# Attention groups in another order, and the down weights rounded beside the first gate stage

## The chip, the cores and the metric

The kernel runs on all 8 cores of one Trainium2 chip. Each core takes two of 16 sequences; nothing is exchanged. The time is that of the slowest core, in microseconds of device time. TensorE is called PE, VectorE DVE, ScalarE ACT, GpSimd POOL and SyncE SP.

## What is computed

```python
# x: (16, 2048, 1024)
x = layernorm(x + attn(x))
x = layernorm(x + ffn(x))

# attn: 16 heads of 64; each query sees the 128 keys before it
local  = softmax(q @ k.T / 8, masked to 0 < distance <= 128) @ v
pooled = x.reshape(B, 64, 32, D).mean(axis=2)        # 64 latent tokens
remote = softmax(rq @ rk.T / 8, chunks before the query's) @ rv @ rout_w
gate   = sigmoid(local @ gl_w + remote @ gr_w)
out    = (gate * local + (1 - gate) * remote) @ out_w

# ffn: inner size 4096, every linear layer quantised
wq = clip(round(w / mean|w|), -1, 1)                 # -1, 0 or 1
xq = round(x * 127 / max|x| of the row)
ffn = bitlinear(silu(bitlinear(x, w_gate)) * bitlinear(x, w_up), w_down)
...
```

## The kernel before

**Two phases.** Attention goes over 16 units `u` of 256 tokens, the feed-forward phase over 8 tiles `i` of 512 tokens. Between them lies an array in HBM, `y1d`. Each engine has its own program, a function that issues its instructions in a fixed order; semaphores alone tie them together. An engine that waits holds up all that its program lists behind.

**Attention.** A unit has eight groups `j`; step `s = 8 v + j` handles four heads of 128 queries. Each step has fixed work: PE computes scores (lines 512 to 519), DVE masks them and takes the row maximum (`v_max`, L864, L867), ACT takes the exponential (`a_exp`, L1362, result `P`), PE transposes it (L529), ACT copies that to `PT` (`a_pt`, L1370), POOL selects the valid part (`g_sel`, L1569, L1571), PE multiplies by the values (L547), DVE normalises (`v_nrm`, L878, L886). PE's scores of the next step wait for the exponential of this one. Between these, the table `FILL` names the other work of a group: `q`, `k`, `v` in four parts each for the next unit (PE L452, L452, L463), `rq` (L474), `rkv` (L486, L490), `x` (transposes of the input, L439), and of the unit before `at`, `lpv` (attention over the latents), `r` (L602, remote output, copied by DVE to `hr`, L978), `lt` (L556), `g` (gate, L614, L615), `o` (output, L624, L627). The table also gives every part one of four PSUM banks in turn: a part waits until the part four places ahead in the table has been read out. So the key part that comes first after the gate parts waits for the tanh of gate part 0 (`a_th`, L1404).

In group 4 ACT does `a_pt`, `a_exp`, `a_lexp` (L1385), then the four `a_th`. POOL computes `d = local - remote` for them (`g_diff`, L1544), and DVE mixes with tanh and `d` (`v_mix`, L988 and L991): two mixes in group 4, one each in groups 5 and 6.

**The weights.** All 96 chunks of 128 x 1024 feed-forward weights (64 gate and up, 32 down) are read twice during attention. In steps 0 to 47 DVE and ACT sum absolute values (`v_p1` L1022, `a_p1` L1412) for the mean. From step 52 on each chunk is loaded again by SP to `slab`, multiplied on POOL (`g_p2`, L1554), turned to -1, 0, 1 as fp8 on ACT (`a_p2`, L1419) and stored to `tape8` in HBM (`a_tape`, L1425). `p2_chunks(s)` says which chunks belong to a step:

```python
lo = max(0, 4 * (s - P2_0) // 3) if s >= P2_0 else 0
```

**Feed-forward.** For tile `i`, `t_gate_up` has 32 steps `c` of 16 matmuls (L748) against weights from `tape8` by a ring of four 1 MB slots; ACT computes silu (L1498, `sg`), DVE the product `inner` (L1199), and every fourth step a maximum over four steps (L1225, 3.69 us). PE's step `c` needs the silu of step `c - 2`. The down matmuls (L797) of a tile come after the gate stage of the next tile, so the down weights are first read in the second gate stage. In the first gate stage, DVE and POOL also normalise the rows of the next tile: statistics at steps 7, 13, 19, 25 (`v_y_piece`), POOL's reciprocal root behind each (`g_y_rstd`, L1608, L1610). The rounded `inner` of a tile lies in `q2`, which is first written in the second gate stage.

Of the kernel before, what the change touches and what calls it, by code (L numbers as in the profile page):

```python
# [22 lines left out]
QG = T // 128  # L23
# [169 lines left out]
def build_program():  # L193
# [124 lines left out]
    def sync_attention(e):  # L318
# [9 lines left out]
        for v in range(0, NU + 2):  # L328
            for j in range(8):
# [18 lines left out]
        assert n == 2 * NCH  # L348
# [5 lines left out]
    def s_ring(e, n):  # L354
# [9 lines left out]
        kind, i, sg = RINGSEQ[n]  # L364
        off = (sg if kind == "gu" else 8 + sg) * 4096
# [1295 lines left out]
```

## Time and profile before

| | |
|---|---|
| three timed runs | 2458.67 us median, 2389.76 to 2530.65 |
| profiled execution | 2387.58 us; slowest core's span 2386.0, cores 2368.1 to 2386.0 |
| PE, DVE, ACT, POOL busy | 90%, 71%, 32%, 19% of the span |
| first scores, last output matmul of attention, first gate matmul | about 75, 940 and 994 us |
| chain that ended last | PE 71%, DVE 7%, ACT 5%, DMA 5% |

The busy share of PE is a mean over stages, so below the stages are read one by one: two units of attention and the first gate stage. In the feed-forward phase it is near 100%; in attention PE waits in small pieces. The chain that ended last, followed back from the end, says only that PE is on it nearly all the time. Which wait ends last in attention has to be read from the timelines of one unit.

### The profile page before, as it was taken

How to read it: one execution, taken by the hardware profiler on the slowest of the kernel's cores; microseconds unless marked ns; L12 is line 12 of the kernel's file. 1: busy time of each engine (PE TensorE's matmuls, PEld its weight loads, DVE VectorE, ACT ScalarE, POOL GpSimd, SP SyncE). 2: the span in 40 equal slices, each digit the busy share in tenths (PEclk: the TensorE clock that was granted, in tenths of full speed). 3: DMA queues.
4: the chain of work that ended last, by engine and by line, in shares of the span. 5: the costliest groups of instructions: out<-in, count | busy, mean ns of one | idle time of the engine just before them, and what ended most of it. 6: DMA issues, size and time to landing. Idle time of an engine off the chain costs nothing.

```text
span 2386.0 us, 42432 instructions; the slowest of 8 cores (2368.1 to 2386.0 us)
## 1 busy us (share of the span) xinstructions
PE 2139.2 (90%) x13474; PEld 1151.5 (48%) x13474; DVE 1684.6 (71%) x2862; ACT 758.6 (32%) x1474; POOL 448.2 (19%) x576
## 2 busy tenths in 40 slices
PE   3788888989999965498999999999999999999997
PEld 2456655656666642144444444444444444444443
DVE  3778787877877784466885875875866866828864
ACT  1466665666667661121210210211201201201100
POOL 1033332555555561000000000000000000000001
PEclk9899999999999987699999999999999999999998
DMA  9866665455666542322243332332332332322312
GB/s 286 219 195 203 196 213 185 139 182 169 192 191 194 190 154 102 144 92 106 89 163 121 132 133 97 126 140 106 133 135 98 141 140 89 124 73 105 124 71 106
DMA packets 91685, 345.76 MB, mean 145 GB/s; under 512 B 10704, under 2 KB 23376, under 8 KB 77136
## 3 DMA queue, kind: packets, MB, share of 16 engines
q1 hardware_dynamic: 63504, 285.83, 35.0%
q10 hardware_dynamic: 23040, 46.15, 5.1%
q0 software_dynamic: 4928, 11.08, 2.9%
q8 instruction: 117, 1.92, 0.3%
q14 instruction: 96, 0.79, 0.1%
HBM read 291.18 MB, written 62.91 MB: 148 GB/s over the span
## 4 chain that ended last, share of the span: by engine, by line
PE 71%; DVE 7%; ACT 5%; issue 5%; DVEq 5%; DMA 5%; ACTq 1%; POOL 0%; SPq 0%; POOLq 0%
PE ps L748 32%; PE ps L797 19%; PE ps L452 6%; PE ps L627 4%; DMA slab<-tff 2%; PE ps L463 2%; ACT P L1362 2%; DVEq L990 1%; DVE pm L1225 1%; DVEq L866 1%; PE ps L529 1%; DVEq L1226 1%; ACT qT L1351 1%; PE ps L547 1%; PE ps L474 1%
## 5 line engine op out<-in xcount | busy, mean ns | idle before, releaser
L748 PE MATMUL ps<-xqT,ring 128*128 128x512 bf16 x4096 | 895.6, 380 | 9.2 <-DVE inner L1199 7.8
L748 PEld LDWEIGHTS ps<-xqT,ring 128*128 128x128 fp8e4 x4096 | 399.7, 98 | 491.2 <-issue 20.1
L1498 ACT ACTIVATE sg<-ps,mcols 128x512 f32<-128x512 f32 x256 | 175.9, 687 | 1061.4 <-PE ps L748 995.4
L797 PE MATMUL ps<-ring,q 128*128 128x512 fp8e4 x2048 | 445.4, 379 | 1.6 <-ACT xqT L1480 1.6
L797 PEld LDWEIGHTS ps<-ring,q 128*128 128x128 bf16 x2048 | 200.0, 98 | 241.4 <-issue 4.3
L1199 DVE TENSOR_TENSOR inner<-sg,ps 128x512 f32<-128x512 f32 x256 | 175.3, 685 | 183.2 <-PE ps L748 181.2
L1225 DVE TENSOR_REDUCE pm<-inner 128x512 f32<-128x2048 f32 x56 | 206.3, 3685 | 2.7 <-DVE inner L1199 2.4
L1362 ACT ACTIVATE P<-ps,nmax 128x128 bf16<-128x128 f32 x512 | 146.2, 374 | 146.4 <-DVE nmax L867 146.0
L1174 DVE TENSOR_TENSOR qt<-inner,sxbc 128x512 f32<-128x512 f32 x256 | 175.5, 686 | 3.8
L452 PE MATMUL ps<-xhT,wk 128*128 128x256 bf16 x1024 | 137.5, 297 | 39.2 <-ACT th L1404 33.7
L1184 DVE TENSOR_SCALAR q<-qt 128x512 bf16<-128x512 f32 x256 | 107.8, 421 | 89.1 <-PE ps L797 89.0
L1608 POOL TENSOR_TENSOR ors<-omv,cols 128x1 f32<-128x1 f32 x32 | 13.1, 410 | 790.4 <-DVE omv L1283 790.4
L1569 POOL TENSOR_SCALAR_AFFINE_SELECT PTm<-PT 128x512 bf16<-128x512 bf16 x120 | 78.7, 656 | 366.6 <-ACT PT L1370 366.4
L452 PEld LDWEIGHTS ps<-xhT,wk 128*128 128x128 bf16 x1024 | 106.8, 106 | 66.2 <-issue 46.5
L627 PE MATMUL ps<-wo,mixT 128*128 128x512 bf16 x512 | 125.3, 389 | 7.3 <-DVE mixT L991 7.1
L452 PE MATMUL ps<-xhT,wq 128*128 128x256 bf16 x1024 | 125.8, 282 | 3.1 <-DVE vT L905 1.8
L463 PE MATMUL ps<-wv,xhT 128*128 128x512 bf16 x512 | 119.5, 383 | 9.9 <-DVE wv L845 9.4
L1608 POOL TENSOR_TENSOR yrs<-ymv,cols 128x1 f32<-128x1 f32 x32 | 7.0, 219 | 594.8 <-DVE ymv L1125 594.8
L1554 POOL TENSOR_SCALAR slab<-slab,mcols 128x1024 f32<-128x1024 f32 x96 | 110.9, 1160 | 16.4 <-DMA slab<-tff 16.1
L452 PEld LDWEIGHTS ps<-xhT,wq 128*128 128x128 bf16 x1024 | 101.1, 101 | 20.3 <-issue 3.7
L1419 ACT ACTIVATE slab<-slab,cols 128x1024 fp8e4<-128x1024 f32 x96 | 109.9, 1179 | 0.0
L1370 ACT ACTIVATE PT<-ps 128x512 bf16<-128x512 bf16 x128 | 76.7, 599 | 86.4 <-PE ps L529 85.6
(151 smaller groups left out, 2490.2 us busy)
## 6 DMA issues: line engine op xcount, KB each, us to landing
slab<-tff SPq DMA_DIRECT2D x192, 512.0 KB, 5.4
ring<-tape SPq DMA_DIRECT2D x96, 1024.0 KB, 4.7
res<-xin SPq DMA_DIRECT2D x32, 512.0 KB, 5.2
y1d<-res SPq DMA_DIRECT2D x32, 512.0 KB, 6.3
ys<-y1d SPq DMA_DIRECT2D x32, 512.0 KB, 7.0
y1nd<-ys ACTq DMA_DIRECT2D x32, 512.0 KB, 2.9
yb<-y1nd SPq DMA_DIRECT2D x32, 512.0 KB, 6.8
yout<-yb ACTq DMA_DIRECT2D x32, 512.0 KB, 2.7
```

Source lines behind the costliest of these rows:

```text
L452: mm = e.matmul(pf(bk, j * 256, (j + 1) * 256), w[:, (och * 8 + k) * 128:(och * 8 + k + 1) * 128], xh(u, k), start=(k == 0), stop=(k == 7))
L463: mm = e.matmul(pf(bk), xh(u, k, g * 128, (g + 1) * 128), A("wv")[:, k * 1024 + h * 512:k * 1024 + (h + 1) * 512], start=(k == 0), stop=(k ...
L627: mm = e.matmul(pf(bk), A("mixT")[:, c * 256 + g * 128:c * 256 + (g + 1) * 128], A("wo")[:, c * 1024 + h * 512:c * 1024 + (h + 1) * 512], ...
L748: mm = e.matmul(pf(bs + og % 4), seg[:, ((og % 8) * 8 + k) * 128:((og % 8) * 8 + k + 1) * 128], A("xqT")[:, (i % 2) * 4096 + k * 512:(i % ...
L797: mm = e.matmul(pf(bk + t), A("q2")[:, kk * 512 + t * 128:kk * 512 + (t + 1) * 128], seg[:, (kk % 16) * 512:(kk % 16 + 1) * 512], start=(k ...
L1174: e.tensor_tensor(A("qt")[:, (c % 2) * 512:(c % 2 + 1) * 512], A("inner")[:, c * 512:(c + 1) * 512], A("sxbc"), ALU.mult).then_inc(sm["v_q ...
L1199: e.tensor_tensor(A("inner")[:, c * 512:(c + 1) * 512], A("sg")[:, (c % 2) * 512:(c % 2 + 1) * 512], pf(bank_s(i) + (2 * c + 1) % 4), ALU. ...
L1225: e.tensor_reduce(A("pm"), src, AX.X, ALU.max, apply_absolute_value=True)
L1362: op = e.activation(A("P")[:, o:o + 128], pf(n // 2, n % 2 * 128, n % 2 * 128 + 128), AF.Exp, bias=A("nmax")[:, (s % 2) * 4 + n:(s % 2) * ...
L1419: e.activation(A("slab8")[:, (k % 4) * 1024:(k % 4 + 1) * 1024], A("slab")[:, (k % 4) * 1024:(k % 4 + 1) * 1024], AF.Sign, bias=A("cols")[ ...
L1498: e.activation(A("sg")[:, (c % 2) * 512:(c % 2 + 1) * 512], pf(bank_s(i) + (2 * c) % 4), AF.Silu, scale=A("mcols")[:, 0:1]).then_inc(sm["a ...
L1554: e.tensor_scalar(w, w, A("mcols")[:, mcol:mcol + 1], MAGIC, ALU.mult, ALU.add).then_inc(sm["g_p2"], 1)
```

## The change

It has three parts. `FILL` and the programs of PE, DVE and ACT put `lpv` ahead of the query parts of group 1, all of query parts 1 to 3 in group 1, and each key and value part one group earlier. In group 4 ACT does the four tanh ahead of the exponential, and in group 1 the copy of `lpv`. And `p2_chunks` covers only the 64 gate and up chunks, over the same 72 steps; the 32 down chunks are loaded by ACT's queue, multiplied by POOL and signed by ACT during the first gate stage, one a step, in four slots that lie in the part of `q2` from rounding 12 on.

```diff
...
+NGU = 64
...
-        [("q", 1, 1), ("q", 2, 1), ("lpv", 0, -1)],
-        [("q", 3, 1), ("r", 0, -1), ("r", 1, -1), ("r", 2, -1), ("r", 3, -1), ("rkv", 0, 0)],
-        [("lt", 1, -1), ("ls", 0, 0), ("rq", 0, 1), ("k", 0, 1)],
...
+        [("lpv", 0, -1), ("q", 1, 1), ("q", 2, 1), ("q", 3, 1)],
+        [("r", 0, -1), ("r", 1, -1), ("r", 2, -1), ("r", 3, -1), ("rkv", 0, 0), ("k", 0, 1)],
+        [("lt", 1, -1), ("ls", 0, 0), ("rq", 0, 1), ("k", 1, 1)],
...
-    lo = max(0, 4 * (s - P2_0) // 3) if s >= P2_0 else 0
-    hi = max(0, 4 * (s - P2_0 + 1) // 3) if s >= P2_0 else 0
-    return range(min(lo, NCH), min(hi, NCH))
+    lo = 8 * (s - P2_0) // 9 if s >= P2_0 else 0
+    hi = 8 * (s - P2_0 + 1) // 9 if s >= P2_0 else 0
+    return range(min(lo, NGU), min(hi, NGU))
...
+        if kind == "dn" and i == 0 and sg == 0:
+            for r in range(4):
+                e.wait_ge(sm["tw%d" % r], NCH // 4 * 16)
...
+        if n == 12:
+            for r in range(4):
+                e.wait_ge(sm["tw%d" % r], NCH // 4 * 16)
...
+                if j == 1 and old:
+                    a_lpv(e, v - 1)
+                if j == 4 and old:
+                    for i in range(4):
+                        a_th(e, v - 1, i)
                 if 0 <= s < NS:
                     a_exp(e, s)
...
+    def a_down_p2(e, k):
+
+        r = k % 4
+        e.wait_ge(sm["g_p2"], k + 1)
+        e.wait_ge(sm["tw%d" % r], (k // 4) * 16)
+        e.activation(A("dslab8")[:, r * 1024:(r + 1) * 1024], A("dslab")[:, r * 1024:(r + 1) * 1024],
+                     AF.Sign, bias=A("cols")[:, 2:3], saturate=False).then_inc(sm["a_p2"], 1)
+        e.wait_ge(sm["a_p2"], k + 1)
+        e.dma_start(out=tape8[:, k * 512:(k + 1) * 512],
+                    in_=dslab8w[:, r * 512:(r + 1) * 512]).then_inc(sm["tw%d" % r], 16)
+        if k + 4 < NCH:
+            a_down_load(e, k + 4)
+
     def a_gate_up(e, i):
         for c in range(32):
             n = 32 * i + c
+            if i == 0 and c >= 1:
+                a_down_p2(e, NGU + c - 1)
...
+        e.wait_ge(sm["y1_st1"], NU * 16)
+        for k in range(NGU, NGU + 4):
+            a_down_load(e, k)
...
+        for c in range(32):
+            g_down_p2(e, NGU + c)
+            if c % 6 == 1 and 7 <= c < 7 + 6 * QG:
+                g_y_rstd(e, 1, c // 6 - 1)
```

PE in groups 1 and 2 of a unit, before. L452 are query parts (16 matmuls each), L590 is `lpv`, L519, L529 and L547 the scores, transposes and values of a step, L602, L486 and L490 `r` and `rkv`:

```order
L452 MATMUL ps<-xhT,wq 128x256 x32
L590 MATMUL ps<-lattnT,rvbd 128x256 x2
L519 MATMUL ps<-kT,qT 128x128 x4
L529 MATMUL ps<-ident,P 128x128 x4
L547 MATMUL ps<-vT,PTm 128x65 x8
L452 MATMUL ps<-xhT,wq 128x256 x16
L602 MATMUL ps<-latoT,wrout 128x256 x16
L486 MATMUL ps<-wrv,poolT 128x256 x8
L490 MATMUL ps<-poolT,wrk 128x8 x16
L519 MATMUL ps<-kT,qT 128x128 x4
```

and now (line numbers are 7 higher; L459 with `wk` is key part 0):

```order
L597 MATMUL ps<-lattnT,rvbd 128x256 x2
L459 MATMUL ps<-xhT,wq 128x256 x48
L526 MATMUL ps<-kT,qT 128x128 x4
L536 MATMUL ps<-ident,P 128x128 x4
L554 MATMUL ps<-vT,PTm 128x65 x8
L609 MATMUL ps<-latoT,wrout 128x256 x16
L493 MATMUL ps<-wrv,poolT 128x256 x8
L497 MATMUL ps<-poolT,wrk 128x8 x16
L459 MATMUL ps<-xhT,wk 128x256 x16
L526 MATMUL ps<-kT,qT 128x128 x4
```

The third query part stands in group 1, `r` is first in group 2, and a key part closes group 2. ACT in group 4, before:

```order
L1370 ACTIVATE PT<-ps 128x512
L1362 ACTIVATE P<-ps,nmax 128x128 x4
L1385 ACTIVATE lp<-lsm 128x512
L1404 ACTIVATE th<-ps 128x512 x4
L1419 ACTIVATE slab_97<-slab,cols 128x1024
L1425 DMA tape<-slab_97 128x512 x2
```

and now:

```order
L1377 ACTIVATE PT<-ps 128x512
L1411 ACTIVATE th<-ps 128x512 x4
L1369 ACTIVATE P<-ps,nmax 128x128 x4
L1392 ACTIVATE lp<-lsm 128x512
L1426 ACTIVATE slab_97<-slab,cols 128x1024
L1432 DMA tape<-slab_97 128x512
```

The tanh stand between PT and the exponential, and one conversion instead of one or two follows. ACT at the start of the first gate stage, before:

```order
L1480 ACTIVATE xqT<-ps 128x8x128
L1498 ACTIVATE sg<-ps,mcols 128x512 x10
L1485 DMA y1nd<-ys 128x1024
L1498 ACTIVATE sg<-ps,mcols 128x512 x4
L1480 ACTIVATE xqT<-ps 128x8x128
```

and now:

```order
L1483 ACTIVATE xqT<-ps 128x8x128
L1496 DMA dslab<-tff 128x1024 x4
L1520 ACTIVATE sg<-ps,mcols 128x512
L1504 ACTIVATE dslab_123<-dslab,cols 128x1024
L1507 DMA tape<-dslab_123 128x512
L1496 DMA dslab<-tff 128x1024
L1520 ACTIVATE sg<-ps,mcols 128x512
L1504 ACTIVATE dslab_123<-dslab,cols 128x1024
L1507 DMA tape<-dslab_123 128x512
L1496 DMA dslab<-tff 128x1024
```

Between two silu now stand a conversion, a store and a load. POOL in the same stage, now; before, it had only the reciprocal roots there:

```order
L1635 TENSOR_TENSOR yrs<-ymv,cols 128x1
L1637 TENSOR_TENSOR yrs<-yrs,cols 128x1
L1655 TENSOR_SCALAR dslab<-dslab,mcols 128x1024 x8
L1635 TENSOR_TENSOR yrs<-ymv,cols 128x1
L1637 TENSOR_TENSOR yrs<-yrs,cols 128x1
L1655 TENSOR_SCALAR dslab<-dslab,mcols 128x1024 x6
L1635 TENSOR_TENSOR yrs<-ymv,cols 128x1
L1637 TENSOR_TENSOR yrs<-yrs,cols 128x1
```

Eight conversions stand ahead of the first reciprocal root of the second tile, and the ninth behind it.

## Rows read from the trace of the kernel before

**Rows 1.** Stretch, length, PE, PEld, DVE, ACT, POOL busy, clock, DMA share, GB/s.

```profile
206.50:261.90 55.40, 48.79 (x432) 32.63 (x432) 43.72 (x88) 36.02 (x84) 17.57 (x24) 0.94 0.66 206
...
582.00:633.00 51.00, 47.24 (x448) 32.29 (x448) 40.40 (x84) 34.84 (x72) 28.12 (x32) 0.97 0.61 195
...
1020.00:1080.00 60.00, 60.00 (x292) 27.68 (x291) 43.60 (x52) 13.60 (x20) 2.21 (x6) 1.00 0.26 97
```

**Rows 2.** PE's waits in one earlier unit, then in one later unit: total, times, longest.

```profile
PE ps L452 <- ACT th L1404: 2.8, 1, 2.8
PE ps L602 <- ACT qT L1351: 2.1, 1, 2.1
PE ps L512 <- ACT P L1362: 1.2, 1, 1.2
...
PE ps L452 <- ACT th L1404: 2.3, 1, 2.3
PE ps L602 <- ACT qT L1351: 0.8, 1, 0.8
```

**Rows 3.** Timeline of PE: start, length, line, count, idle before; first an earlier unit.

```profile
303.77 0.60 PE L602 MATMUL ps<-latoT,wrout 128*128 128x256 bf16 x4 [2.15 <-ACT qT L1351]
...
605.74 0.23 PE L517 MATMUL ps<-kT,qT 64*128 64x128 bf16 x2
...
612.50 0.23 PE L517 MATMUL ps<-kT,qT 64*128 64x128 bf16 x2
...
613.32 3.65 PE L452 MATMUL ps<-xhT,wq 128*128 128x256 bf16 x32
...
617.12 0.23 PE L517 MATMUL ps<-kT,qT 64*128 64x128 bf16 x2
...
623.71 0.23 PE L517 MATMUL ps<-kT,qT 64*128 64x128 bf16 x2
...
629.00 0.39 PE L512 MATMUL ps<-kT,qT 64*128 64x256 bf16 x4
...
633.94 5.32 PE L452 MATMUL ps<-xhT,wk 128*128 128x256 bf16 x32 [2.25 <-ACT th L1404]
...
639.19 0.39 PE L512 MATMUL ps<-kT,qT 64*128 64x256 bf16 x4
...
644.46 0.39 PE L512 MATMUL ps<-kT,qT 64*128 64x256 bf16 x4
...
649.56 0.40 PE L512 MATMUL ps<-kT,qT 64*128 64x256 bf16 x4 [0.68 <-ACT P L1362]
```

**Rows 4.** Timeline of ACT, group 4 of the later unit.

```profile
630.15 0.60 ACT L1370 ACTIVATE PT<-ps 128x512 bf16<-128x512 bf16 x1 [0.25 <-issue]
...
632.99 2.07 ACT L1404 ACTIVATE th<-ps 128x512 bf16<-128x512 f32 x4
```

**Rows 5.** Timelines of DVE (two units) and of POOL.

```profile
317.06 1.49 DVE L988 SCALAR_TENSOR_TENSOR d<-th,d 128x512 f32<-128x512 bf16 x1 [2.42 <-POOL d L1544]
...
619.59 0.42 DVE L886 TENSOR_TENSOR localQ<-ps,rr 128x256 bf16<-128x256 f32 x1
...
633.70 1.23 DVE L988 SCALAR_TENSOR_TENSOR d<-th,d 128x512 f32<-128x512 bf16 x1 [1.81 <-ACT th L1404]
...
632.13 5.38 POOL L1544 TENSOR_TENSOR d<-localT,hr 128x512 f32<-128x512 bf16 x4
```

**Rows 6.** The page's groups of the conversion, POOL and ACT.

```profile
L1554 POOL TENSOR_SCALAR slab<-slab,mcols 128x1024 f32<-128x1024 f32 x96 | 110.9, 1160 | 16.4 <-DMA slab<-tff 16.1
...
L1419 ACT ACTIVATE slab<-slab,cols 128x1024 fp8e4<-128x1024 f32 x96 | 109.9, 1179 | 0.0
```

**Rows 7.** Timeline of PE, last full unit.

```profile
894.60 0.61 PE L512 MATMUL ps<-kT,qT 64*128 64x256 bf16 x4 [9.03 <-ACT P L1362]
```

**Rows 8.** The slab loads' line: min, median, max to landing.

```profile
DMA to landing us min/median/max: 3.2/5.4/35.6
```

**Rows 9.** Timelines of POOL and of ACT in the first gate stage.

```profile
1031.60 0.19 POOL L1608 TENSOR_TENSOR yrs<-ymv,cols 128x1 f32<-128x1 f32 x1 [44.77 <-DVE ymv L1125]
...
1029.76 0.69 ACT L1498 ACTIVATE sg<-ps,mcols 128x512 f32<-128x512 f32 x1 [2.77 <-PE ps L748]
```

More of the change, by code:

```diff
@@ L247, in build_program @@
     sb["stage"] = nc.alloc_sbuf_tensor_at("stage", [128, 8192], F32, offset=where["P"])
+    sb["dslab"] = nc.alloc_sbuf_tensor_at("dslab", [128, 4096], F32, offset=where["q2"] + 12288)
+    sb["dslab8"] = nc.alloc_sbuf_tensor_at("dslab8", [128, 4096], FP8, offset=where["q2"] + 28672)
     slab8w = sb["slab8"].bitcast(BF16).ap()
+    dslab8w = sb["dslab8"].bitcast(BF16).ap()
     ring8w = sb["ring8"].bitcast(BF16).ap()
@@ L667, in tensor_attention @@
                         t_qk(e, "q", v + 1, 2)
-                    if old:
-                        t_lpv(e, v - 1)
+                        t_qk(e, "q", v + 1, 3)
                 if j == 2:
-                    if new:
-                        t_qk(e, "q", v + 1, 3)
                     if old:
@@ L677, in tensor_attention @@
                         t_rkv(e, v)
+                    if new:
+                        t_qk(e, "k", v + 1, 0)
                 if j == 3:
@@ L690, in tensor_attention @@
                     if new:
-                        t_qk(e, "k", v + 1, 1)
                         t_qk(e, "k", v + 1, 2)
+                        t_qk(e, "k", v + 1, 3)
                 if j == 5:
-                    if new:
-                        t_qk(e, "k", v + 1, 3)
                     if v + 2 < NU:
@@ L700, in tensor_attention @@
                         t_v(e, v + 1, 0)
+                        t_v(e, v + 1, 1)
                 if j == 6 and new:
-                    t_v(e, v + 1, 1)
                     t_v(e, v + 1, 2)
+                    t_v(e, v + 1, 3)
                 if j == 7:
-                    if new:
-                        t_v(e, v + 1, 3)
                     if old:
@@ L1071, in vector_attention @@
                         v_rkv(e, v)
+                    if new:
+                        v_k(e, v + 1, 0)
                 if j == 3:
@@ L1085, in vector_attention @@
                     if new:
-                        v_k(e, v + 1, 2)
+                        v_k(e, v + 1, 3)
                 if j == 5:
-                    if new:
-                        v_k(e, v + 1, 3)
                     if v == -1:
@@ L1105, in vector_attention @@
                         v_lp(e, v)
-                    if new:
-                        v_v(e, v + 1, 3)
                     if old:
@@ L1444, in scalar_attention @@
                         a_at(e, v - 1)
-                if j == 1:
-                    if new:
-                        a_q(e, v + 1, 1)
-                        a_q(e, v + 1, 2)
-                    if old:
-                        a_lpv(e, v - 1)
-                if j == 2 and new:
-                    a_q(e, v + 1, 3)
+                if j == 1 and new:
+                    for i in range(1, 4):
+                        a_q(e, v + 1, i)
                 if j == 3 and old:
                     a_lt(e, v - 1, 1)
-                if j == 4:
-                    if now:
-                        a_lexp(e, v)
-                    if old:
-                        for i in range(4):
-                            a_th(e, v - 1, i)
+                if j == 4 and now:
+                    a_lexp(e, v)
                 if j == 5 and v + 2 < NU:
@@ L1490, in a_out_store, with a_down_load @@
             sm["out_st%d" % t], 16)
+    def a_down_load(e, k):
+        e.dma_start(out=A("dslab")[:, (k % 4) * 1024:(k % 4 + 1) * 1024],
+                    in_=hv["tff"][:, k * 1024:(k + 1) * 1024]).then_inc(sm["ch%d" % (k % 4)], 16)
+    def a_down_p2(e, k):
[9 more added lines that the diff above has]
+            a_down_load(e, k + 4)
     def a_gate_up(e, i):
@@ L1621, in g_out_rstd, with g_down_p2 @@
         g_rstd(e, A("ors")[:, t:t + 1], A("omv")[:, 2 * t + 1:2 * t + 2]).then_inc(sm["g_oa"], 1)
+    def g_down_p2(e, k):
+        n = NCH + k
+        w = A("dslab")[:, (k % 4) * 1024:(k % 4 + 1) * 1024]
+        e.wait_ge(sm["ch%d" % (k % 4)], (n // 4 + 1) * 16)
+        e.tensor_scalar(w, w, A("mcols")[:, 6:7], MAGIC, ALU.mult, ALU.add).then_inc(sm["g_p2"], 1)
     def gpsimd_ffn(e):
@@ L1625, in gpsimd_ffn @@
             g_y_rstd(e, 0, t)
-        for i in range(NTILE):
+        for c in range(32):
+            g_down_p2(e, NGU + c)
+            if c % 6 == 1 and 7 <= c < 7 + 6 * QG:
+                g_y_rstd(e, 1, c // 6 - 1)
+        for i in range(1, NTILE):
             if i >= 2:
```

25 lines of the change are left out of this document (15 added, 10 removed), and 8 rows, old and new, of the table FILL.

## The prediction, made before the kernel ran

> **What bounds the kernel now.** I read the busy time by stage first. In a 60 us window of the first gate stage TensorE (PE) is busy for all 60 us [rows 1]; it stays so to the end. Attention is the other stage: one unit (256 tokens, eight groups numbered 0 to 7 here) takes about 55 us in the first third and 51 later, with PE busy 48.8 and 47.2 us of it at a granted clock a little under 1 [rows 1]. The change touches no PE work, so it can pay only where PE waits or runs at its lower clock level in attention, and it can lose in the first gate stage, where nothing is idle.
>
> The waits of PE within one unit of each kind [rows 2]: the key matmuls of group 4 wait 2.8 or 2.3 us for ScalarE's (ACT) tanh, the rout matmuls of group 2 wait 2.1 or 0.8 us for the last query copy, the scores 1.2 us for an exponential. After the tanh wait PE is on the 1.2 GHz level: 32 key matmuls take 5.32 us where 32 query matmuls take 3.65 [rows 3]. So that wait costs 2.3 + 1.7 = 4.0 us, in 14 such units. That is on offer. What decides is what stands just behind it.
>
> **Tanh ahead of the exponential (group 4).** In the unit whose group 4 starts at 629.00, PE ends the gate matmuls at 633.94 - 2.25 = 631.7 [rows 3], but ACT first does the exponential, which waits for VectorE (DVE), then lp; the tanh begins at 632.99. Put ahead, the first tanh can follow PT, which ends at 630.75 [rows 4], as soon as its gate matmuls are done, and PE's next key matmul starts at about 631.6. PE's 2.3 us are gone. But DVE's first mix also needs d from GpSimd (POOL): that block begins at 632.13 and takes 5.38 us for four, so the first is done at 633.5; the mix starts at 633.70 now. It gains 0.2 us. In the earlier units it waits for POOL already, 2.42 us [rows 5], and gains nothing. Behind the mixes on DVE stands the row maximum of group 5, behind that its exponential, and behind that the scores of group 6. In later units DVE loses a further wait of some 0.75 us for a key matmul between the mixes, since that part now comes one group earlier, and those scores move from 644.46 [rows 3] to about 643.2. In earlier units they don't move.
>
> **Query parts 1 to 3 together in group 1, key and value parts one group earlier.** From one group's start to the next [rows 3], less the waits and the clock, PE's work in groups 0 to 7 is 6.8, 4.6, 5.8, 5.3, 6.1, 5.3, 4.4 and 7.1 us (the next unit starts 51.0 us after this one, at 656.7). After it is 6.8, 6.4, 5.8, 5.3, 6.1, 5.3, 4.4, 5.4: group 1 gets a query part (16 matmuls, 1.8 us), group 7 gives a value part. Group 1 can bear it, since DVE has least work there. The last query copy is ready about 2 us before rout asks for it, so that wait goes. One comes in its place: rout now stands first in group 2, and the rkv matmuls need DVE's first hr copy, which stands behind maximum and norm of the same group. The norm ends at 620.0, 2.9 us after the group's start [rows 3, 5], the copy takes 0.7, PE is there after 2.6: 1.0 us, and much the same in earlier units.
>
> **Following PE and DVE round a unit** gives these starts. Later unit: group 4 at 629.0, group 5 635.1, group 6 643.2, group 7 647.9 (649.56 before), group 0 653.3 (656.7), group 1 660.1, group 2 666.5, group 3 673.1, group 4 678.4, where a period of 51.4 gives 680.4. So 2.0 us less per unit. PE's waits in it are 0.5 and 1.4 for key copies (the value parts stand four banks behind them), 1.2 for the exponential before group 6, 0.4, 1.0 for hr. Each is below the 2.15 us wait after which four rout matmuls took only 0.60 us [rows 3], so I take the clock as full. Earlier unit: the chain ACT copy, POOL select, d, mix stays, held up by ACT's and DVE's sums of absolutes; what arrives is the earlier end of group 2, about 1.1 us.
>
> **A third fewer chunks beside attention.** 32 chunks of 1.16 us on POOL and 1.18 on ACT leave it [rows 6]. Both engines have idle time, so I book nothing except in the last full unit: POOL waits there for a slab transfer just ahead of its select, d and mix come late, and PE is idle 9.03 us [rows 7]. With one chunk instead of two there, 2 us go. Bounds: 0, and 9.
>
> **What the first gate stage gets.** 32 times a load of 0.5 MB (5.4 us to landing [rows 8]), POOL 1.16, ACT 1.18, a store. ACT then needs 0.69 for silu, 1.18, and about 0.8 to issue two transfers: 2.7 us of each 3.46 us step. Loads run three steps ahead, 10.4 us. So it is covered, except where POOL's queue is blocked. POOL does chunk 8 behind the rstd for the second tile's first rows, and that cannot start before 1031.60 [rows 9], because DVE's statistics stand behind its maximum over four chunks. Chunk 8 ends on POOL at 1033.6, on ACT at 1034.9, and the silu behind it starts at 1035.6; it starts at 1029.76 now [rows 9]. PE asks for that bank 1.5 steps after silu could start, at 1034.95, and gets it at 1036.3: 1.3 us. The third such place (chunk 20) falls on a maximum too, say 1.5 us; the other two don't. So 3 us more, between 0 and 12 (all four places at 3 us). In the second gate stage the 13th rounding waits for stores that ended tens of us before. ACT's wait for the y1 stores is met before the rows for the first tile are read.
>
> DVE and POOL get in each other's way: four d take 5.38 us [rows 5], and DVE idles at the mix. The Trainium skill, "SBUF — State Buffer", section "Who interferes with whom", says that a GpSimd instruction that reads SBUF and a DVE instruction with two SBUF inputs, or in a two-port mode, exclude each other for their whole length. By that rule each of some 19 such DVE instructions in this stage could be held for one new chunk, by that page 19 x 1.16 = 22 us of DVE time, of the 30 us that it has idle there, so the sum would stay.
>
> **The sum.** The profiled execution took 2387.58 us, its slowest core 2386.0. Earlier units 6 x 1.1 = 6.6, later ones 9 x 2.0 = 18, last full unit 2, stage +3: 2387.6 - 23.6 = 2364 us. The timed runs have a median of 2458.67 and begin at 2389.76; the profiled execution is like the fastest, so my figure is for an execution like it, and a median may stand above. 2%, 48 us, is about what a measurement of this kernel can tell from no change.
>
> **Rivals.**
> (A) PE-bound: DVE's chain has more slack than I give it, so tanh wait, its clock loss and the rout wait go whole with nothing late behind. 14 x (2.4 + 1.7) = 57 and 14 x 0.5 = 7 of rout, less 3: 2327 us. For it: the waits are named for ACT. Against: the mixes are late in both kinds of unit [rows 5].
> (B) The clock: my new waits in groups 5 and 6 stand close together (0.5, 1.4, 1.2; up to 2.4 at once in earlier units). If the clock falls there as it does after 2.25 us [rows 3], 1.7 us come back in 15 units, 25 us: 2389 us, no change.
> (C) Slower: the stage becomes bound by its loads. Four slots give four steps, 13.8 us, for load, POOL, ACT and issue (3.2 us beside the load). From a landing time of 10.6 us on, each round is longer than PE's. Landings range from 3.2 to 35.6 us [rows 8], and ring and row loads go on beside. At 20 us a round takes 23.2: 8 x 9.4 = 75 us, 2439 us. Against: the median of 5.4 was had under heavier traffic than the stage has now.
> (D) The output matmuls of group 7 now stand 1.8 us sooner behind the last mix, which beside POOL can end late: 1 us in half the units, inside my range.
>
> **Chances.** Main case 0.5 (2342 to 2378), A 0.2, B 0.22, C 0.08. To hold 8 in 10, with the unknown costs and some room for a median above the profiled execution: 2325 to 2425. Faster by over 2% (below 2340): A and a little of the main case, 0.22. Slower by over 2%: 0.06. Within: 0.72.
>
> **What would show it.** Right: unit period 49 to 50 us late and 54 early; key matmuls wait for tanh under 1.5 us; rkv waits for hr about 1 us; group 6's scores wait 1 to 2.5 us for P; two gaps of about 1.5 us in the first gate stage, ACT idle for dslab on POOL. Wrong: a period of 46 to 47 (A); 0.97 on the clock, with slow value matmuls (B); POOL waiting for dslab transfers (C).

## The result and the profile after

The changed kernel takes 2382.92 us in the median of 7 runs (2379.22 to 2481.54), the kernel before 2424.65 in the median of 7 (2389.76 to 2530.65). Those medians hold runs in which one die ran at a lower clock; without them the ratio is 0.9968 with a 95% interval of 0.9957 to 0.9979, a gain of about 8 us where 23.6 were forecast. The profiled execution of the changed kernel took 2391.75 us; its cores 0 and 1 lost some 12 us late in the feed-forward phase, which the other six did not, so I read the stages as medians of the eight cores.

| us, median of 8 cores | before | after |
|---|---|---|
| first tanh of attention | 149.6 | 153.4 |
| unit period, units 1 to 5 | 54.75 | 54.00 |
| unit period, units 6 to 13 | 51.39 | 50.05 |
| last two units | 81.9 | 82.0 |
| last output matmul ends | 935.9 | 923.8 |
| from there to the first gate matmul | 52.2 | 54.9 |
| first gate stage | 120.5 | 129.1 |
| all that follows | 1271.2 | 1271.2 |

A unit period runs from a unit's first tanh to the next one's. Attention gained 12 us and the first gate stage gave 8.6 of them back.

The stretches of [rows 1], core 0 of the kernel after: stretch, length, busy time of PE, PEld, DVE, ACT, POOL, clock, DMA share, GB/s.

```profile
206.50:261.90 55.40, 49.30 (x446) 32.82 (x447) 43.26 (x89) 38.34 (x89) 19.23 (x25) 0.97 0.72 203
582.00:633.00 51.00, 46.10 (x449) 31.48 (x448) 40.91 (x85) 31.20 (x66) 25.68 (x30) 1.00 0.52 143
1020.00:1080.00 60.00, 56.81 (x273) 25.71 (x272) 44.63 (x50) 31.24 (x36) 19.27 (x19) 0.97 0.85 269
```

The clock of the later unit is 1.00 where it was 0.97. The gate stage, where PE was busy for 60 of 60 us, is no longer full.

One later unit of core 0, 620.90 to 670.72, the timeline of PE that answers to [rows 2] and [rows 3]: the starts of its groups, and every wait.

```profile
620.90 0.39 PE L519 MATMUL ps<-kT,qT 64*128 64x256 bf16 x4
627.01 0.39 PE L519 MATMUL ps<-kT,qT 64*128 64x256 bf16 x4
631.96 1.89 PE L470 MATMUL ps<-wv,xhT 128*128 128x512 bf16 x8 [1.20 <-DVE kT L900]
634.68 0.40 PE L519 MATMUL ps<-kT,qT 64*128 64x256 bf16 x4 [0.83 <-ACT P L1369]
639.26 0.39 PE L519 MATMUL ps<-kT,qT 64*128 64x256 bf16 x4
...
644.77 0.39 PE L519 MATMUL ps<-kT,qT 64*128 64x256 bf16 x4
...
651.53 0.39 PE L519 MATMUL ps<-kT,qT 64*128 64x256 bf16 x4
...
652.94 0.38 PE L597 MATMUL ps<-lattnT,rvbd 128*128 128x256 bf16 x2 [0.45 <-ACT lattnT L1398]
...
658.50 0.39 PE L519 MATMUL ps<-kT,qT 64*128 64x256 bf16 x4
...
662.32 1.03 PE L493 MATMUL ps<-wrv,poolT 128*128 128x256 bf16 x8 [1.11 <-DVE hr L983]
...
665.43 0.39 PE L519 MATMUL ps<-kT,qT 64*128 64x256 bf16 x4
...
670.72 0.39 PE L519 MATMUL ps<-kT,qT 64*128 64x256 bf16 x4
```

Waits for tanh (2.3) and the query copy (0.8) have gone. Four others stand there, together 3.6 us. In the kernel before, the unit from 605.74 on had 4.1 us: beside those two, 0.68 for an exponential [rows 3] and 0.35 for POOL's selection:

```profile
650.63 0.40 PE L547 MATMUL ps<-vT,PTm 128*128 128x65 bf16 x8 [0.35 <-POOL PTm L1571]
```

So the waits shrank by 0.5 us, and the 32 key matmuls run at the full clock now, 3.66 us for 5.32 [rows 3].

What feeds it in group 4 (to [rows 4] and [rows 5]), timelines of ACT, then POOL, then DVE:

```profile
622.45 2.06 ACT L1411 ACTIVATE th<-ps 128x512 bf16<-128x512 f32 x4
```

```profile
622.56 0.63 POOL L1596 TENSOR_SCALAR_AFFINE_SELECT PTm<-PT 128x512 bf16<-128x512 bf16 x1 [2.96 <-ACT PT L1377]
...
623.75 5.39 POOL L1571 TENSOR_TENSOR d<-localT,hr 128x512 f32<-128x512 bf16 x4
```

```profile
625.07 1.49 DVE L993 SCALAR_TENSOR_TENSOR d<-th,d 128x512 f32<-128x512 bf16 x1 [1.29 <-POOL d L1571]
```

Tanh is early now (1.55 us after the group's start, 3.99 before), but DVE's first mix still waits 1.29 us for d. POOL was idle for 2.96 us just ahead of this, then selected first.

The last full unit (to [rows 7]), timeline of PE:

```profile
863.65 0.40 PE L519 MATMUL ps<-kT,qT 64*128 64x256 bf16 x4 [2.18 <-ACT P L1369]
...
869.07 0.61 PE L519 MATMUL ps<-kT,qT 64*128 64x256 bf16 x4 [2.40 <-ACT P L1369]
...
877.16 0.61 PE L519 MATMUL ps<-kT,qT 64*128 64x256 bf16 x4 [6.50 <-ACT P L1369]
```

The first gate stage (to [rows 8] and [rows 9]). The page's line of the new loads, with the median time to landing at its end:

```profile
dslab<-tff ACTq DMA_DIRECT2D x32, 512.0 KB, 7.1
```

The timelines of POOL, of ACT, and of PE with all its gaps up to 1070:

```profile
1014.54 0.19 POOL L1635 TENSOR_TENSOR yrs<-ymv,cols 128x1 f32<-128x1 f32 x1 [11.65 <-DVE ymv L1129]
1015.41 4.83 POOL L1655 TENSOR_SCALAR dslab<-dslab,mcols 128x1024 f32<-128x1024 f32 x4
```

```profile
1016.68 1.15 ACT L1504 ACTIVATE dslab<-dslab,cols 128x1024 fp8e4<-128x1024 f32 x1 [6.75 <-POOL dslab L1655]
...
1018.88 0.69 ACT L1520 ACTIVATE sg<-ps,mcols 128x512 f32<-128x512 f32 x1 [1.05 <-issue]
```

```profile
1019.71 7.07 PE L753 MATMUL ps<-xqT,ring 128*128 128x512 bf16 x32 [1.99 <-ACT sg L1520]
1047.13 1.89 PE L753 MATMUL ps<-xqT,ring 128*128 128x512 bf16 x8 [0.91 <-DVE inner L1206]
1049.32 0.61 PE L735 MATMUL ps<-ident,xqTM 128*128 128x128 bf16 x8 [0.31 <-DVE xqTM L1154]
1065.71 4.52 PE L753 MATMUL ps<-xqT,ring 128*128 128x512 bf16 x13 [1.97 <-ACT sg L1520]
```

POOL stands 11.65 us on a root whose input isn't there, with landed chunks queued behind it (four run off in one block of 4.83 us). ACT stands 6.75 us for the first of them with a silu queued behind, and PE loses 1.99 us for the silu's bank. The same comes again at 1060 to 1066, and there PE is on its 1.2 GHz level behind the wait: 13 matmuls take 4.52 us, where 8 take 1.89 at 1047.13.

### The profile page after: what moved, and what is told of

Read it like the earlier page. It is cut to its first block, busy times and chain, and to the rows that moved or that the text cites. A ratio compares the mean times of both kernels' runs of the same rounds, so it can differ in the third digit from the quotient of the medians.

```text
span 2390.2 us, 42409 instructions; the slowest of 8 cores (2370.2 to 2390.2 us)
## 1 busy us (share of the span) xinstructions
PE 2146.8 (90%) x13474; PEld 1144.7 (48%) x13474; DVE 1682.4 (70%) x2862; ACT 764.1 (32%) x1474; POOL 452.9 (19%) x576
## 4 chain that ended last, share of the span: by engine, by line
PE 71%; DVE 9%; DVEq 6%; issue 5%; DMA 4%; ACT 2%; POOL 1%; SPq 1%; ACTq 0%; POOLq 0%
PE ps L753 31%; PE ps L802 19%; PE ps L459 6%; PE ps L634 5%; PE ps L470 2%; DMA slab<-tff 2%; DVEq L995 2%; DVE pm L1232 2%; DVE d L993 1%; DVEq L871 1%; PE ps L609 1%; PE ps L481 1%; PE ps L536 1%; PE ps L519 1%; PE ps L554 1%
## 5 line engine op out<-in xcount | busy, mean ns | idle before, releaser
L802 PE MATMUL ps<-ring,q 128*128 128x512 fp8e4 x2048 | 458.3, 387 | 1.6 <-ACT xqT L1483 1.6
L470 PE MATMUL ps<-wv,xhT 128*128 128x512 bf16 x512 | 124.5, 394 | 20.2 <-DVE kT L900 15.4
L459 PE MATMUL ps<-xhT,wk 128*128 128x256 bf16 x1024 | 121.5, 275 | 15.5 <-DVE kT L900 6.3
L459 PE MATMUL ps<-xhT,wq 128*128 128x256 bf16 x1024 | 122.0, 280 | 5.7 <-DVE vT L910 4.3
L459 PEld LDWEIGHTS ps<-xhT,wk 128*128 128x128 bf16 x1024 | 99.3, 99 | 32.7 <-issue 20.1
L459 PEld LDWEIGHTS ps<-xhT,wq 128*128 128x128 bf16 x1024 | 101.4, 100 | 24.6 <-issue 7.1
L869 DVE COPY_PREDICATED ps<-newer,ps 128x256 f32<-128x256 uint8 x256 | 96.7, 422 | 5.5 <-issue 0.5
L872 DVE TENSOR_REDUCE nmax<-ps 128x4 f32<-128x512 f32 x128 | 88.5, 691 | 9.8 <-issue 0.4
```

Source lines behind the costliest of these rows:

```text
L459: mm = e.matmul(pf(bk, j * 256, (j + 1) * 256), w[:, (och * 8 + k) * 128:(och * 8 + k + 1) * 128], xh(u, k), start=(k == 0), stop=(k == 7))
L470: mm = e.matmul(pf(bk), xh(u, k, g * 128, (g + 1) * 128), A("wv")[:, k * 1024 + h * 512:k * 1024 + (h + 1) * 512], start=(k == 0), stop=(k ...
L802: mm = e.matmul(pf(bk + t), A("q2")[:, kk * 512 + t * 128:kk * 512 + (t + 1) * 128], seg[:, (kk % 16) * 512:(kk % 16 + 1) * 512], start=(k ...
L869: e.copy_predicated(sc[:, hh, 0], A("newer").unsqueeze(1).to_broadcast([128, 2, 128]), sc[:, hh, 1])
```

## The experiments

Fourteen kernels, each timed beside the kernel before. The ratio is to that kernel, with its 95% interval; all periods and stages are medians of eight cores in the profiled execution.

**The two halves of the change, and tanh alone.** The new order with its tanh, all 96 chunks staying beside the attention; the down weights moved, with the old order; and in the kernel before only this:

```diff
+                if j == 4 and old:
+                    for i in range(4):
+                        a_th(e, v - 1, i)
                 if 0 <= s < NS:
                     a_exp(e, s)
@@ and out of its old place, behind a_lexp @@
-                    if old:
-                        for i in range(4):
-                            a_th(e, v - 1, i)
```

order_only: 

> The new group order and tanh first, all 96 chunks converted beside attention as before. Theory 1 (the order gives the gain in attention, the moved down weights only cost): unit periods as in the changed kernel, about 54.1 us early and 50.1 to 50.4 late, first gate stage back at 120.5 us; about 17 us under the kernel before, ratio 0.993. Theory 2 (a good part of the gain in later units came from the 32 chunks that left them): later period 50.8 or more, ratio 0.996.

Measured: 0.9987 (0.9976 to 0.9997). Early period 54.21, later 51.81.

down_only: 

> Only the down weights moved, groups and tanh in the old order. Theory 1: unit periods as before (54.8 early, 51.4 late, within 0.3), first gate stage 129 us, so 8 to 9 us slower, ratio 1.0035. Theory 2: later period 50.6 or less, ratio 1.000.

Measured: 0.9989 (0.9980 to 0.9998). Early 55.14, later 50.35, last two units 79.7, stage 127.8.

tanh_only: 

> The kernel before with nothing but the four tanh ahead of the exponential in group 4. Theory 1 (d from GpSimd and the mixes behind it set the end of group 5): PE's wait for tanh shrinks from 2.3 to 2.8 us to about 1 or none, but scores of group 6 move by under 1 us, the query-copy wait of group 2 stays; periods fall by 0.3 to 0.8 us, 5 to 12 us in all, ratio 0.996. Rival (PE-bound): each unit gets 2.3 us of wait and 1.7 us of clock back, 55 us, ratio 0.977.

Measured: 0.9975 (0.9958 to 0.9992). Early 54.91, later 50.53.

With 96 chunks the new order and the early tanh together make a later unit 0.4 us longer than before, while the tanh alone makes it 0.9 shorter. So the gain of the later units is not the order's. The leaving chunks, for which I booked nothing, give 1.0 us a later unit by themselves.

The tanh's 0.9 us are not waiting time either. PE's waits over seven later units, core 2, say where it went (total, times, longest). The kernel before:

```profile
PE ps L452 <- ACT th L1404: 16.0, 7, 3.0
PE ps L602 <- ACT qT L1351: 9.2, 7, 1.8
PE ps L512 <- ACT P L1362: 5.2, 9, 0.8
```

and with the early tanh alone:

```profile
PE ps L463 <- DVE kT L895: 14.0, 8, 2.8
PE ps L512 <- ACT P L1362: 10.3, 15, 1.0
PE ps L602 <- ACT qT L1351: 9.2, 7, 1.9
PE ps L452 <- ACT th L1404: 1.0, 1, 1.0
```

15 of 16 us of tanh waits went, and 14.0 came for the key copies, which stand behind DVE's mix; all of PE's waits together are 35.8 us before and 36.9 with the early tanh. What the edit gave back is the clock. The same block of 32 key matmuls on core 2, before and with the early tanh:

```profile
626.83 5.32 PE L452 MATMUL ps<-xhT,wk 128*128 128x256 bf16 x32 [2.17 <-ACT th L1404]
```

```profile
623.35 3.66 PE L452 MATMUL ps<-xhT,wk 128*128 128x256 bf16 x32
```

In the kernel before 33 of the 64 such blocks in the later units of the eight cores ran at the lower level; half of 1.7 us is the 0.9 us.

**The first gate stage.** The kernel after, with POOL's roots later in its queue, behind chunks whose turn comes when the statistics are there:

```diff
-            if c % 6 == 1 and 7 <= c < 7 + 6 * QG:
-                g_y_rstd(e, 1, c // 6 - 1)
+            if c in (9, 14, 21, 26):
+                g_y_rstd(e, 1, (9, 14, 21, 26).index(c))
```

root_later: 

> The changed kernel with GpSimd's four reciprocal roots of the second tile behind down chunks 9, 14, 21 and 26 instead of 7, 13, 19 and 25. If the chunk that is queued behind a root is what holds the silu, PE's two gaps of 2.0 us in the first gate stage and the clock loss after the second go, and the stage falls from 129 to 123 or 124 us: 5 us under the changed kernel, ratio to the kernel before 0.994. If the stage's cost is the DMA issues and conversions on ScalarE's queue, or DVE held by GpSimd, it stays at 127 or more.

Measured: 0.9929 (0.9916 to 0.9943). The stage takes 121.0 us, attention is as before this edit (later period 50.05). POOL's queue, timeline of core 0:

```profile
1009.51 0.19 POOL L1635 TENSOR_TENSOR yrs<-ymv,cols 128x1 f32<-128x1 f32 x1 [7.17 <-DVE ymv L1129]
1010.38 1.12 POOL L1655 TENSOR_SCALAR dslab<-dslab,mcols 128x1024 f32<-128x1024 f32 x1
1011.94 1.12 POOL L1655 TENSOR_SCALAR dslab<-dslab,mcols 128x1024 f32<-128x1024 f32 x1 [0.44 <-DMA dslab<-tff]
```

It still stands on the root, for 7.17 us, but only one chunk is ready behind it and the next has just to land. The same loads, roundings and stores run, so of the 8.6 us that the stage had grown, 8.1 were the roots' places in one queue, 0.5 is left for all the rest. PE's two waits of 2 us for a silu are gone. The timed ratios, 0.9968 and 0.9929, agree: 9 us.

**POOL's d ahead of its selection.** In both kinds of unit the mix waits for d, and POOL was idle just before. The theory from here on: d sets groups 4 to 6, once tanh is early.

```diff
+                if j == 4 and old:
+                    g_diff(e, v - 1, 0)
                 if 0 <= s - 2 < NS:
                     g_sel(e, s - 2)
                 if j == 4 and old:
-                    for i in range(4):
+                    for i in range(1, 4):
                         g_diff(e, v - 1, i)
```

both (the kernel after, later roots, this): 

> The kernel after with POOL's roots later (2369.1 us in the profile before this one) and, in group 4 of each unit, POOL's product d of part 0 ahead of its selection work. Theory D (DVE's first mix waits for this product, and groups 4 to 6 follow it): DVE's wait of 1.3 us for d goes, the later units fall from a period of 50.05 to about 48.8 us, and 15 units give 15 to 20 us: about 2352 us, 0.986 of the kernel before. Rival (the selection behind d then comes late for the exponential's consumers, and PE waits for P instead): a period of 49.9 or more, at most 2 us in all, 0.992.

Measured: 0.9837 (0.9818 to 0.9857), early 52.41, later 48.77, stage 120.0.

order_diff (the new order, 96 chunks, this): 

> The new order with all 96 chunks beside the attention (later units' period 51.8 us), with POOL's product d of part 0 ahead of its selection work. Theory D: the wait of the first mix goes and the period falls by over 1 us a later unit, to about 50.6, ratio about 0.992. Rival (what holds these units is DVE's and ACT's own work with the chunks, not d): period 51.5 to 51.8, ratio 0.998.

Measured: 0.9930 (0.9915 to 0.9946), early 52.43, later 50.90.

diff_only (the kernel before, this alone): 

> The kernel before with POOL's product d of part 0 ahead of its selection work and nothing else. Theory D (d binds the mix only where the tanh are early): in the kernel before DVE's mix waits for tanh (8.5 us in seven units) more than for d (3.8), so the gain is 0.3 to 0.5 us a unit at most, 2 to 7 us, ratio 0.997 to 1.0. Rival (d binds there as well): period down by over 1 us, ratio 0.992 or less.

Measured: 0.9989 (0.9978 to 1.0), early 55.17, later 51.28.

tanh_diff (the kernel before, this and the early tanh): 

> The kernel before with both small moves in group 4 (four tanh ahead of the exponential, product d of part 0 ahead of the selection), old order, all 96 chunks beside the attention. Theory D: the two together give more than the sum of each alone (tanh alone gave 0.25%): period 49 to 49.5 us in the later units, 53 in the early ones, 25 to 35 us in all, ratio 0.986 to 0.990. Rival (with 96 chunks DVE, ACT and POOL have no room, so that the wait goes to another place): ratio 0.995 or more.

Measured: 0.9855 (0.9841 to 0.9870), early 53.09, later 48.65.

Alone the two edits give 0.11% and 0.25%, together 1.45%: both feed one instruction, which waits for the later of them. (DVE's waits for d at this mix, over seven later units of core 2, are 3.8 us in the kernel before, 9.3 with the early tanh and 2.2 with both.) Group 4 and 5 with both (the kernel both, core 2), the timeline of POOL, then of DVE:

```profile
606.04 1.15 POOL L1571 TENSOR_TENSOR d<-localT,hr 128x512 f32<-128x512 bf16 x1 [1.06 <-ACT localT L1385]
607.94 0.63 POOL L1596 TENSOR_SCALAR_AFFINE_SELECT PTm<-PT 128x512 bf16<-128x512 bf16 x1 [0.75 <-ACT PT L1377]
...
609.12 4.76 POOL L1571 TENSOR_TENSOR d<-localT,hr 128x512 f32<-128x512 bf16 x3
```

```profile
609.07 0.68 DVE L993 SCALAR_TENSOR_TENSOR d<-th,d 128x512 f32<-128x512 bf16 x1
609.83 1.49 DVE L996 SCALAR_TENSOR_TENSOR mixT<-hr,d 128x512 bf16<-128x512 bf16 x1
```

The first d runs in time that POOL had idle, and the mix waits for nothing. It also starts 0.05 us ahead of POOL's next d (609.07 against 609.12) instead of after it, and takes 0.68 us instead of 1.49; now it is POOL's d that is slow, 4.76 us for three, where the one that ran alone took 1.15. The wait alone (1.3 us) counts none of this.

**What the new order costs.** The old order with everything else:

tanh_down_root (down weights moved, tanh early, later roots): 

> The order of before with the four tanh ahead of the exponential, 64 chunks beside the attention, and POOL's roots later in the first gate stage: the new group order is the only thing missing against the kernel with later roots (2369.1 us). Theory O (the new order costs the later units about as much as it gives the early ones): later period 49.4 to 50.0, early units 54.9, in all 2366 to 2372 us, ratio 0.991 to 0.994. Rival (the new order is what brings the later period to 50.05, tanh and fewer chunks overlap in what they give): period 50.3 or more, 2376 us, ratio 0.996.

Measured: 0.9911 (0.9893 to 0.9928), early 54.63, later 48.86, stage 120.9.

tanh_down_root_diff (with the first d ahead as well): 

> The same with POOL's product d of part 0 ahead of its selection work in group 4. Theory D: with tanh first, DVE's mix waits for d in the old order too (9.3 us in seven units with tanh alone), so the period falls by about 1 us, 12 to 18 us in all against the same kernel without it. Rival (the wait for d is followed by one for the key copies, 14.0 us in seven units with tanh alone): at most 3 us.

Measured: 0.9800 (0.9783 to 0.9817), early 52.79, later 46.93, stage 121.2.

| later period, us | 96 chunks | 64 chunks |
|---|---|---|
| old order, as before | 51.39 | 50.35 |
| old order, early tanh | 50.53 | 48.86 |
| new order, early tanh | 51.81 | 50.05 |
| old order, early tanh, first d ahead | 48.65 | 46.93 |
| new order, early tanh, first d ahead | 50.90 | 48.77 |

Row by row the new order costs a later unit 1.2 to 2.3 us whatever stands beside it; in the early units it gives 0.3 to 0.7 us. I first put the cost down to its own waits, and moved the two that looked movable, on the kernel both:

```diff
@@ rkv_late @@
-        [("r", 0, -1), ("r", 1, -1), ("r", 2, -1), ("r", 3, -1), ("rkv", 0, 0), ("k", 0, 1)],
+        [("r", 0, -1), ("r", 1, -1), ("r", 2, -1), ("r", 3, -1), ("k", 0, 1), ("rkv", 0, 0)],
@@ rkv_lpv_late, in addition @@
-        [("lpv", 0, -1), ("q", 1, 1), ("q", 2, 1), ("q", 3, 1)],
+        [("q", 1, 1), ("q", 2, 1), ("q", 3, 1), ("lpv", 0, -1)],
```

rkv_late: 

> The new order with later roots and POOL's first product first (2351.8 us, later period 48.8 us), with the first key part ahead of the pooled value work in group 2 on PE and DVE. Theory W (the new order costs the later units its own waits: PE 8.1 us in seven units for hr before the pooled work, 3.6 for the mix, 3.2 for the attended latent): the wait for hr goes, later period 47.7 to 48.0, 10 to 14 us in all, ratio about 0.979. Rival (the wait moves on, to the value copies or P of the next groups): period 48.6 or more, at most 3 us.

Measured: 0.9858 (0.9833 to 0.9883), later period 48.79.

rkv_lpv_late: 

> The same, and the latent product behind the three query parts in group 1 instead of ahead of them. Theory W: the 0.45 us wait for the attended latent goes as well, later period about 47.4, 4 to 6 us more than with the later pooled work alone. Rival (ACT's copy of the latent then comes late for the four recall products of group 2): no gain, or 2 to 5 us lost.

Measured: 0.9947 (0.9926 to 0.9967), early 54.18, later 50.47.

Both missed. The wait for hr stands before whatever follows the recall products, as the timeline of PE with rkv_late shows; the fill items share four banks in turn, and any next one needs one that hr empties. Over seven later units of core 2 it is 8.1 us in both kernels.

```profile
646.85 1.91 PE L459 MATMUL ps<-xhT,wk 128*128 128x256 bf16 x16 [1.02 <-DVE hr L983]
```

With the latent product last in group 1, the waits for hr (8.1 to 1.5 us over seven later units of core 2) and for the attended latent (3.2 to none) did go, and the later unit still lost 1.7 us. I put that down to the recall products standing right behind the latent product, but the trace shows another cause. The edit moved the product on PE and left ACT's copy of it (L1405) where it was, ahead of the exponential of group 1. So ACT stands for a product that now comes at the end of the group, the exponential behind it is late, and PE waits for that and falls to its 1.2 GHz level: the 16 recall matmuls take 2.49 us for 1.91. The timeline of ACT, then of PE, core 2 with rkv_lpv_late:

```profile
608.15 0.60 ACT L1405 ACTIVATE latoT<-ps 128x512 bf16<-128x512 f32 x1 [4.83 <-PE ps L597]
608.64 1.13 ACT L1369 ACTIVATE P<-ps,nmax 128x128 bf16<-128x128 f32 x4
```

```profile
609.92 0.23 PE L524 MATMUL ps<-kT,qT 64*128 64x128 bf16 x2 [1.92 <-ACT P L1369]
...
610.75 2.49 PE L609 MATMUL ps<-latoT,wrout 128*128 128x256 bf16 x16
```

So this run does not say what the product's place costs with a copy that moves along. I took each half of the order onto the old one (tanh_down_root_diff). The programs of PE, DVE and ACT follow the table in each of these:

```diff
@@ q_part: groups 1 and 2 @@
-        [("q", 1, 1), ("q", 2, 1), ("lpv", 0, -1)],
-        [("q", 3, 1), ("r", 0, -1), ("r", 1, -1), ("r", 2, -1), ("r", 3, -1), ("rkv", 0, 0)],
+        [("lpv", 0, -1), ("q", 1, 1), ("q", 2, 1), ("q", 3, 1)],
+        [("r", 0, -1), ("r", 1, -1), ("r", 2, -1), ("r", 3, -1), ("rkv", 0, 0)],
@@ kv_part: keys and values one place earlier @@
-        [("q", 3, 1), ("r", 0, -1), ("r", 1, -1), ("r", 2, -1), ("r", 3, -1), ("rkv", 0, 0)],
-        [("lt", 1, -1), ("ls", 0, 0), ("rq", 0, 1), ("k", 0, 1)],
-        [("g", 0, -1), ("g", 1, -1), ("g", 2, -1), ("g", 3, -1), ("k", 1, 1), ("k", 2, 1)],
-        [("k", 3, 1), ("x", 0, 2), ("x", 1, 2), ("v", 0, 1)],
-        [("v", 1, 1), ("v", 2, 1)],
-        [("v", 3, 1), ("o", 0, -1), ("o", 1, -1), ("lt", 0, 0)]]
+        [("q", 3, 1), ("r", 0, -1), ("r", 1, -1), ("r", 2, -1), ("r", 3, -1), ("rkv", 0, 0), ("k", 0, 1)],
+        [("lt", 1, -1), ("ls", 0, 0), ("rq", 0, 1), ("k", 1, 1)],
+        [("g", 0, -1), ("g", 1, -1), ("g", 2, -1), ("g", 3, -1), ("k", 2, 1), ("k", 3, 1)],
+        [("x", 0, 2), ("x", 1, 2), ("v", 0, 1), ("v", 1, 1)],
+        [("v", 2, 1), ("v", 3, 1)],
+        [("o", 0, -1), ("o", 1, -1), ("lt", 0, 0)]]
```

q_part: 

> The old order with tanh first, first product first, moved down weights and later roots (2340.9 us, later period 46.93, early 52.79), with the query half of the new order alone: the latent product first and three query parts in group 1, so that group 2 begins with the recall products; keys and values stand as in the old order. Theory Q (this half costs the later units what the new order does, as the recall products now follow the latent product and their banks with nothing between): later period 48.3 to 48.8, early 52.4 to 52.8, ratio about 0.985. Theory K (the other half costs it): later period 46.9 to 47.3, ratio 0.980.

Measured: 0.9788 (0.9759 to 0.9817), early 52.43, later 47.94.

kv_part: 

> The same base with the key and value half of the new order alone: each key and value part one place earlier, the first key part in group 2 behind the pooled value work, no value part in group 7. Theory Q: later period 46.9 to 47.3, ratio 0.980 or a little less. Theory K (keys and values one place earlier put PE's work ahead of what the groups 5 to 7 wait for, P and the mix): later period 48.0 or more, ratio 0.984 or more.

Measured: 0.9836 (0.9805 to 0.9866), early 53.26, later 47.85.

Neither theory: each half costs a later unit about 1.0 us (46.93 to 47.94 and 47.85), and their sum, 1.9, is the whole (48.77). In the same 357 us of core 2, seven to seven and a half later units, PE's waits are 17.6 us with neither half, 23.6 with the query half and 22.6 with the other. Waits of PE in a unit that the old order does not have, timeline of core 2 with q_part:

```profile
627.88 0.38 PE L597 MATMUL ps<-lattnT,rvbd 128*128 128x256 bf16 x2 [0.45 <-ACT lattnT L1400]
637.17 1.03 PE L493 MATMUL ps<-wrv,poolT 128*128 128x256 bf16 x8 [1.02 <-DVE hr L984]
```

and with kv_part, whose second row is the old order's wait, still there:

```profile
628.97 1.89 PE L634 MATMUL ps<-wo,mixT 128*128 128x512 bf16 x8 [1.00 <-DVE mixT L997]
...
649.10 0.60 PE L609 MATMUL ps<-latoT,wrout 128*128 128x256 bf16 x4 [0.54 <-ACT qT L1359]
```

The query half trades 5.7 us of qT in those seven units for 3.2 of lattnT and 8.1 of hr. The key and value half takes the value part out of group 7, the output matmuls then stand right behind the last mix, and wait 5.1 us for it where they waited for nothing. In the early units q_part gains 0.4 us and kv_part loses 0.5, so it is the query half that helps there, though the two do not add up to the whole, which gains 0.4. By the timed runs q_part equals the old order within the intervals.

## Why the prediction was wrong, point by point

- **Tanh first, and what stands behind it.** As forecast: the tanh wait went, the first mix waits for d (1.29 us), its gain is small, and the clock loss is gone (granted clock 1.00). But "2.3 + 1.7 = 4.0 us, in 14 such units" took the clock term from one unit. In the later units of the kernel before 33 key blocks ran at the lower level and 31 at the full one, all behind waits of 2.15 to 2.96 us; the two rows under the last heading are such a pair. Rival A, 57 us, fell on this, and B too: the waits of up to 1.2 us in the later unit left the clock up.
- **The walk round a later unit.** Against its group 4 it gave 6.1, 14.2, 18.9, 24.3, 31.1, 37.5, 44.1 and 49.4 us for the next eight group starts; the unit above has 6.11, 13.78, 18.36, 23.87, 30.63, 37.60, 44.53 and 49.82. The hr wait was forecast at 1.0 and is 1.11; the 0.45 for lattnT was not foreseen. The sum in the walk was off, too: the waits that it lists, 4.5 us, on its 45.5 us of work make a unit of 50.0 us, not 49.4, and so a gain of 1.4. And **here the step failed**: I wrote that the new order and the early tanh give this, and that "both engines have idle time, so I book nothing" for the chunks. With the chunks in place they lead to 51.81 us, not 49.4, and what brought 50.05 is the chunks' leaving, worth 1.0 to 2.1 us a later unit in the table's five rows. Idle shares of ACT and POOL said nothing about it. My reading, which no run took apart, is that a chunk stands in their queues in front of a select, a d or an exponential for which someone waits. That the period came within 0.7 us of the forecast was luck: the order's loss and the chunks' relief of 1.8 us, neither of them in the sum, hid each other. The median gain was 1.34 us, and of 9 x 2.0 = 18 us some 11 came.
- **Earlier units.** 0.75 us against 1.1: 4 of 6.6 us. Three of the four periods fell by 1.2 to 1.3 us; the last, just ahead of the first chunk, rose from 54.9 to 55.8.
- **Last full unit.** The longest wait there is 6.50 us for 9.03 in [rows 7], but the last two units take 82.0 us for 81.9. With the moved down weights alone they take 79.7, the 2 us booked; with the early tanh alone 84.3, so it is the tanh that took them back (old order with both: 81.3). Why it does so there was not tried; with the first d ahead as well they take 77.8 (the kernel both).
- **First gate stage.** The mechanism, chunks behind POOL's root and the silu behind them on ACT, was right, and shown by moving the roots. The size was off: 8.6 us, not 3. The silu gaps are 1.99 and 1.97 us where I had 1.3 and 1.5; two more places that I had ruled out cost 0.91 and 0.96 for inner; and the lower clock after the later gap cost some 1.5 us: together 7.3 of the 8.6. I had counted one chunk of delay and there were four in the queue. The loads landed in 7.1 us, under the 10.6 of rival C, which did not come. Its sign, POOL waiting for dslab, did (42.9 us in the stage on core 0), but tells nothing: with the later roots it is 50.8 us and the stage is 8.1 us shorter.
- **DVE beside POOL.** The mean ys takes 1.21 us in this stage for 0.81 before, so they do get in each other's way. With the later roots it takes 1.21 as well and the stage 121.0 us: it costs what the prediction said, nothing. By the Trainium skill, "SBUF — State Buffer", section "Who interferes with whom", a GpSimd instruction that reads SBUF and a DVE instruction with two SBUF inputs exclude each other, and the one that is issued first keeps the other waiting for its whole length; the trace agrees, with the DVE mix at 1.49 us where it starts behind a d and at 0.68 where it starts 0.05 us ahead of one.
- **Rival D.** It was put inside the range as 1 us in half the units. In the kernel after it hardly shows (1.4 us in seven units), but it is most of the cost of the key and value half once the mixes are not late for another reason: 5.1 of 6.4 us in seven units.
- **The sum.** Booked 26.6 us in attention and 3 against; measured -12.1 in attention, +2.7 between the phases and +8.6. Attention's figure has a start 3.8 us later in it, and that start lies between 146.9 and 154.5 us in the kernels tried, the crossing between 52.2 and 54.9, without an order that I can name. So the profile has a gain of 1 us where the timed runs have 8; which part of that is the change's and which one execution's is open.

## What to carry to other kernels

Where an instruction waits for two producers, moving one gives almost nothing and moving both gives more than their sum (0.25% and 0.11%, together 1.45%): list all that it needs before costing a move. An engine's idle share doesn't tell what work taken off it is worth; ask what stands behind that work in its queue, in one stage and in the other, since 32 chunks gave a microsecond or two per unit where they left and cost 8 us where they came, nearly all of it by the place of four tiny instructions. Work that moves on one engine has to move in the queues of the engines that read it, too: with a copy left behind, a unit took 1.7 us more. A reordering that shows the forecast time may still be a loss: undo it alone before keeping it. Here the old order with four other edits ran at 0.980 and its query half at 0.979, the whole new order at 0.984.

## What the runs showed that I had not expected

- A wait for a bank moves with the place, not with the work: with rkv_late the same 1.02 us for hr stood before a key product instead.
- POOL's idle time of 2.96 us ahead of its selection could hold a d, and with the early tanh an early unit gains 1.8 to 1.9 us by it, a later one 0.9 to 1.9 (four pairs of kernels).
- The length of a wait did not tell the clock behind it. In the last full unit of the kernel after, behind 2.18 us four scores still took 0.40 us, the 2.4 GHz level (863.65), and behind 2.40 us they took 0.61, the 1.2 GHz level. In the kernel before, the same block on core 0 took 5.32 us behind the shorter wait and 3.65 behind the longer. A unit with 0.4 to 1.2 us at each wait kept the clock at 1.00.

```profile
626.05 5.32 PE L452 MATMUL ps<-xhT,wk 128*128 128x256 bf16 x32 [2.16 <-ACT th L1404]
...
678.78 3.65 PE L452 MATMUL ps<-xhT,wk 128*128 128x256 bf16 x32 [2.24 <-ACT th L1404]
```
